# First group's rows of 18 small embedding tables looked up by one-hot matmul instead of gathered

### What is the reference?

```python
e = jnp.stack([tbl_f[ids[:, f]] for f in range(39)], axis=1)     # b, 39, 16
x0 = xk = e
outs = []
for W in (f0, f1, f2):                                           # 128 columns each
    z = jnp.einsum('bfd,bgd->bfgd', x0, xk).reshape(b, f * g, d)
    xk = jnp.einsum('bpd,pm->bmd', z, W)
    outs.append(xk)
z = jnp.sum(jnp.concatenate(outs, axis=1), axis=-1)              # b, 384
h = jnp.concatenate([z, dense_ctx], axis=1)
h = jnp.maximum(h @ W_top1 + b_top1, 0.0)
h = jnp.maximum(h @ W_top2 + b_top2, 0.0)
y = h @ W_top3
```

### Which lines change?

The 18 tables of 1000 or 1250 rows are loaded whole, as 125 partitions of 8 or 10 rows (`load_small`), into the place of w2, whose own load comes later. VectorE compares the ids of the first group with the row number each partition starts at, which gives one-hot rows; TensorE transposes them (5 turns of up to four), ScalarE copies them back, and TensorE multiplies them by the table blocks, three tables at a time (6 picks), which brings the 8 or 10 rows of the partition of each id. VectorE then masks the right row out and sums into `xg`. All of VectorE's part stands ahead of its split of w1. GpSimd gathers only the 21 large tables for the first group; the other seven groups gather all 39. The zero fill of `blk` moves from VectorE at the start to four pieces on ScalarE in the first group's loop. The second copy of w0 in `w0_twice` is cut to the rows that are read. Slots of layer 2, the MLP, the permutations and of some transfers move by up to four, most of them later.

```diff
...
 XR_ACT, XR_DVE = (2, 4, 6), (0, 1, 3, 5)
 FX = F + 1
+SMALL_ROWS, SMALL_PER = 125, 10
+PICK, TURN = 3, 4
 ALL_QUADS = GROUPS * QUADS
 HALF = D // 2
 XW = RPC * F + 1
...
-DT_SLOT = 19
-P2_SLOT = [29 + 4 * t for t in range(NBLK)]
-S2_SLOT, S2_PER_SLOT = 108, 1
-MLP1_SLOT = (153, 157, 161, 165)
-MLP2_SLOT = (170, 173)
-MLP3_SLOT = 176
+DT_SLOT = 21
+P2_SLOT = [29 + 15 * t // 4 for t in range(NBLK)]
+S2_SLOT, S2_PER_SLOT = 110, 1
+MLP1_SLOT = (156, 159, 162, 165)
+MLP2_SLOT = (171, 174)
+MLP3_SLOT = 179
 LATE = MLP3_SLOT + 2 - SLOTS
-XP_SLOT = [82 + 4 * q for q in range(QUADS)]
-XP_T_SLOT = (93, 105, 149, SLOTS + 25)
+XP_SLOT = [86 + 4 * q for q in range(QUADS)]
+XP_T_SLOT = (95, 105, 152, SLOTS + 25)
 XT_AFTER = 2
-LAST_HALF_SLOT, Y_SLOT, DENSE_SLOT, HALF_SLOT, BLOCKS_SLOT = 11, 21, 22, 96, 112
+LAST_HALF_SLOT, Y_SLOT, DENSE_SLOT, HALF_SLOT, BLOCKS_SLOT = 11, 23, 24, 96, 112
 GATHER_LAST, GATHER_FROM = 7, 10
+ZERO_SLOT = (52, 62, 72, 82)
 GATHER_TILES = GATHER_LAST + TILES - GATHER_FROM
...
         def sem(name):
             return ctx.enter_context(nc.semaphore(name))
+        small = sorted((f for f in range(F) if tables[f].shape[0] <= SMALL_ROWS * SMALL_PER), key=lambda f: tables[f].shape[0])
+        per = [tables[f].shape[0] // SMALL_ROWS for f in small]
+        assert all(tables[f].shape[0] == SMALL_ROWS * q for f, q in zip(small, per)) and len(small) % PICK == 0
+        assert all(len(set(per[k:k + PICK])) == 1 for k in range(0, len(small), PICK))
+        large = [f for f in range(F) if f not in small]
         ident = sb("ident", [P, P])
         v_hi = sb("v_hi", [RPC * F, CHUNKS, M], F32R)
...
         xr = p2[:].rearrange("g f m -> g (f m)")[:, 0:CHUNKS * TQ * RPC * F].rearrange("g (c d p) -> g c d p", c=CHUNKS, d=TQ)
         va, vb, vs = x2[0:RPC * F, 0:CHUNKS, :], x2[0:RPC * F, CHUNKS:2 * CHUNKS, :], x2r[0:RPC * F, 0:CHUNKS, :]
+        w2_flat, parts_flat, blk_flat = (t[:].rearrange(f"g {a} {b} -> g ({a} {b})") for t, a, b in
+                                         ((w2_sb, "f", "m"), (parts.rearrange("p a s m -> p a (s m)"), "a", "n"), (blk, "t", "n")))
+        widths = [q * D + 1 for q in per]
+        block_of = [w2_flat[0:SMALL_ROWS, sum(widths[:i]):sum(widths[:i + 1])] for i in range(len(small))]
+        def scratch(flat, sizes):
+            at, out = 0, []
+            for n in sizes:
+                out.append(flat[:, at:at + n])
+                at += n
+            return out
+        n_small = len(small)
+        onehot, ids_f, first_row, q_mask, picked_q, q_no, *row_nos = scratch(
+            parts_flat, (n_small * SMALL_ROWS, F, PICK, PICK * SMALL_PER, PICK * SMALL_PER * D, SMALL_PER) +
+            (SMALL_ROWS + 1,) * len(set(per)))
+        row_no = dict(zip(sorted(set(per)), row_nos))
+        not_before, onehot_t = scratch(blk_flat, (n_small * (SMALL_ROWS + 1), n_small * P))
+        onehot = onehot.rearrange("p (i r) -> p i r", r=SMALL_ROWS)
+        not_before = not_before.rearrange("p (i r) -> p i r", r=SMALL_ROWS + 1)
+        onehot_t = onehot_t[0:SMALL_ROWS]
         w0_twice = nc.dram_tensor("w0_twice", (2, F, 2 * F, M), FP32).ap()
         x0_rows = nc.dram_tensor("x0_rows", (P, D, FX), FP32).ap()
...
         ids_in = sem("ids_in")
         dense_in = sem("dense_in")
         gathered = sem("gathered")
+        small_in = [sem(f"small_in{k}") for k in range(len(small) // PICK)]
...
         x0_rows_in = sem("x0_rows_in")
         blk_in = sem("blk_in")
         rot_in = [sem(f"rot_in{c}") for c in range(CHUNKS)]
...
         y_copied = sem("y_copied")
         first_banks = (*u_ps, z_ps)
+        small_banks = (a_ps, z_ps, x1_ps, post_ps)
+        TURNS, PICKS = -(-n_small // TURN), n_small // PICK
+        PICK_STEPS = 2 + 2 * PICK
         block = ctx.enter_context(nc.Block())
...
                     product = (n - 2) * QSLOTS + (Z1_AT if n == 2 else Z_AT)[c]
                     if j * SLOTS + s == max(in_xt, product + 1):
                         yield n, c
+        def x0_is_gathered(eng, g):
+            eng.wait_ge(gathered, 16 * (F * (g + 1) - n_small))
+            if g == 0:
+                eng.wait_ge(pick_step, PICKS * PICK_STEPS)
+        def load_small(eng, which):
+            for i in which:
+                f, q = small[i], per[i]
+                eng.dma_start(block_of[i][:, 0:q * D], tables[f].rearrange("(r q) d -> r (q d)", q=q)).then_inc(small_in[i // PICK], 16)
         def xp_is_ready(eng, g, quads=QUADS):
...
         def _(sp):
             sp.dma_start(ids_all[:, 0, :], ids[0:P, :]).then_inc(ids0_in, 16)
             sp.dma_start(ident[:], c_ident).then_inc(ident_in, 16)
+            load_small(sp, range(0, n_small, 2))
             for mirrored in range(2):
                 src = w0.rearrange("(g f) m -> f g m" if mirrored else "(f g) m -> f g m", g=F)
-                for twice in range(2):
-                    sp.dma_start(w0_twice[mirrored, :, F * twice:F * (twice + 1), :], src).then_inc(w0_in, 16)
+                for first, n in ((0, F), (F, ROT - 1)):
+                    sp.dma_start(w0_twice[mirrored, :, first:first + n, :], src[:, 0:n, :]).then_inc(w0_in, 16)
             sp.wait_ge(w0_in, 16 * 4)
             for mirrored, dst in ((0, va), (1, vb)):
                 for r in range(RPC):
...
                                    ap=[[(2 * F + 1) * M, F], [RPC * M, n], [1, M]])
                     sp.dma_start(dst[F * r:F * (r + 1), 0:n, :], rows).then_inc(v_in, 16)
             sp.dma_start(ids_all[:, 1:GROUPS, :], ids[P:B, :].rearrange("(j p) f -> p j f", p=P)).then_inc(ids_in, 16)
-            sp.dma_start(w2_sb[:], w2.rearrange("(f g) m -> g f m", g=M)).then_inc(w2_in, 16)
             sp.wait_ge(zeroed, 3)
             sp.dma_start(wt1_sb[:, 0:3, :], wt1[0:3 * P, :].rearrange("(k p) n -> p k n", p=P)).then_inc(mlp_in, 16)
             sp.dma_start(wt1_sb[0:DENSE, 3, :], wt1[3 * P:3 * P + DENSE, :]).then_inc(mlp_in, 16)
...
             def blocks(g):
                 xp_is_ready(sp, g)
+                if g == 0:
+                    sp.wait_ge(blk_zeroed, len(ZERO_SLOT))
                 reach(sp, blk_in, BLK * 2 * 16 * g)
                 sp.dma_start(x0_rows, xp[:, g % 2, :, XW - FX:XW]).then_inc(x0_rows_in, 16)
                 sp.wait_ge(x0_rows_in, 16 * (g + 1))
...
             for c in range(CHUNKS):
                 rotate(1, c)
-            sp.wait_ge(blk_zeroed, 1)
+            sp.wait_ge(block_ready, PICKS)
+            sp.dma_start(w2_sb[:], w2.rearrange("(f g) m -> g f m", g=M)).then_inc(w2_in, 16)
             for j in range(GROUPS):
                 for s in range(SLOTS):
                     if s == LAST_HALF_SLOT and j > 0:
...
             def gathers(g, first, last):
                 if first == 0 and g > 0:
                     xp_is_ready(pool, g - 1)
-                for f in range(first, last):
+                for f in range(first, last) if g else large:
                     pool.indirect_dma_start(xg[:, D * f:D * (f + 1)], None, tables[f],
                                             bass.IndirectOffsetOnAxis(ap=ids_all[:, g, f:f + 1], axis=0)).then_inc(gathered, 16)
...
             def spread(n):
                 return min(F, -(-F * n // GATHER_TILES))
+            for q in row_no:
+                pool.iota(row_no[q], [[q, SMALL_ROWS + 1]], base=0, channel_multiplier=0,
+                          allow_small_or_imprecise_dtypes=True).then_inc(counted, 1)
+                i, n, w = per.index(q), per.count(q), q * D + 1
+                at = sum(widths[:i])
+                pool.iota(w2_flat[0:SMALL_ROWS, at:at + n * w].rearrange("p (i w) -> p i w", w=w)[:, :, w - 1], [[0, n]], base=0,
+                          channel_multiplier=q, allow_small_or_imprecise_dtypes=True).then_inc(counted, 1)
+            pool.iota(q_no, [[1, SMALL_PER]], base=0, channel_multiplier=0,
+                      allow_small_or_imprecise_dtypes=True).then_inc(counted, 1)
             pool.wait_ge(ids0_in, 16)
             gathers(0, 0, F)
-            pool.wait_ge(gathered, 16 * F)
+            x0_is_gathered(pool, 0)
             for q in range(1, QUADS):
                 permute_x0(pool.tensor_copy, 0, q).then_inc(xp0_ready, 1)
             pool.wait_ge(ids_in, 16)
...
                 for r in range(TQ):
                     last = pe.transpose(out[0:RPC * F, r * P:(r + 1) * P], xp[:, g % 2, q * TQ + r, 0:RPC * F], ident[:])
                 last.then_inc(xt_ready, 1)
+            def bank_is_seen(n):
+                if 0 <= n - len(small_banks) < TURNS:
+                    pe.wait_ge(onehot_copied, n - len(small_banks) + 1)
+                elif n >= len(small_banks):
+                    pe.wait_ge(pick_step, (n - len(small_banks) - TURNS) * PICK_STEPS + 2 + PICK)
+            def look_up():
+                pe.wait_ge(onehot_step, n_small + 2)
+                for n in range(TURNS):
+                    bank_is_seen(n)
+                    for k, i in enumerate(range(TURN * n, min(n_small, TURN * (n + 1)))):
```

(69 more changed lines are left out.)

### Where does the old version spend its time?

One profiled execution on the slowest core, in us unless ns is written; L12 is line 12 of the kernel. 1 busy time (PEld: TensorE's weight loads), 2 busy tenths in 40 slices (PEclk: granted clock), 3 DMA queues, 4 the chain that ended last, 5 costly groups with the idle time before them and its releaser, 6 DMA issues.

```text
span 1339.4 us, 22686 instructions
## 1 busy us (share of the span) xinstructions
PE 1255.2 (94%) x5973; PEld 1017.8 (76%) x5973; DVE 1146.2 (86%) x3615; ACT 808.7 (60%) x2493; POOL 990.8 (74%) x978
## 2 busy tenths in 40 slices
PE   0399999999999999999999999999999999999998
PEld 0267777767888788787888778887887878888886
DVE  4299999988889988998889988898899988899970
ACT  3156666666566755666566765667556665666543
POOL 7788788877888688886887878786888855555640
PEclk9999999999999999999999999999999999999999
DMA  8331132203222132212312132221312123120201
GB/s 254 87 88 52 32 90 56 61 19 83 61 55 52 20 87 56 63 37 46 86 43 59 25 83 59 53 57 20 88 54 62 39 44 85 40 55 25 36 1 16
DMA packets 106443, 77.89 MB, mean 58 GB/s; under 512 B 52535, under 2 KB 79161, under 8 KB 106237
## 3 DMA queue, kind: packets, MB, share of 16 engines
q1 hardware_dynamic: 95066, 71.31, 21.1%
q0 software_dynamic: 9984, 2.58, 2.1%
q10 hardware_dynamic: 1264, 2.56, 0.6%
HBM read 15.84 MB, written 5.74 MB: 16 GB/s over the span
## 4 chain that ended last, share of the span: by engine, by line
PE 75%; DVE 8%; POOL 8%; ACT 5%; issue 4%; DMA 0%; ACTq 0%; DVEq 0%; POOLq 0%
PE u_ps L525 50%; PE x_ps L500 9%; PE post_ps L553 5%; DVE parts L838 5%; PE post_ps L545 4%; POOL xg L420 4%; POOL parts L311 3%; PE post_ps L563 2%; ACT parts L728 2%; DVE z_ps L760 1%; PE post_ps L571 1%; DVE z_lo L751 1%; ACT xp L634 1%; PE post_ps L468 1%; PE u_ps L545 1%
## 5 line engine op out<-in xcount | busy, mean ns | idle before, releaser
L838 DVE SCALAR_TENSOR_TENSOR parts<-u_ps,xp,parts 128x128 f32<-128x128 f32 x2816 | 777.9, 343 | 66.8 <-PE u_ps L525 58.0
L728 ACT ACTIVATE parts<-u_ps,xp 128x128 f32<-128x128 f32 x1920 | 552.9, 373 | 385.8 <-PE u_ps L525 376.8
L311 POOL TENSOR_TENSOR parts<-parts 128x1024 f32<-128x1024 f32 x508 | 621.7, 1224 | 206.4 <-DVE parts L838 91.7
L525 PE MATMUL u_ps<-w_hi,x_hi 128*128 128x512 f32 (+1 forms) x1280 | 558.0, 436 | 9.1 <-DVE parts L838 5.5
L525 PE MATMUL u_ps<-w_hi,x_lo 128*128 128x512 f32 (+1 forms) x1280 | 496.1, 388 | 0.0
L525 PE MATMUL u_ps<-w_lo,x_hi 128*128 128x512 f32 (+1 forms) x1280 | 495.1, 387 | 0.0
L420 POOL DMA_INDIRECT xg<-tbl,ids_all x312 | 297.2, 952 | 90.5 <-issue 67.2
L525 PEld LDWEIGHTS u_ps<-w_hi,x_hi 128*128 128x128 f32 x1280 | 241.6, 189 | 76.2 <-DVE parts L838 27.3
L525 PEld LDWEIGHTS u_ps<-w_hi,x_lo 128*128 128x128 f32 x1280 | 240.2, 188 | 49.1
L525 PEld LDWEIGHTS u_ps<-w_lo,x_hi 128*128 128x128 f32 x1280 | 242.2, 189 | 39.6
L662 ACT ACTIVATE z_hi<-z_ps 117x512 fp32r<-117x512 f32 (+1 forms) x217 | 131.5, 606 | 65.9 <-DVE z_ps L760 61.8
(11 more groups left out here) (70 smaller groups left out, 586.9 us busy)
## 6 DMA issues: line engine op xcount, KB each, us to landing
x_rot<-xt SPq DMA_DIRECT2D x620, 78.0 KB
x2r<-x SPq DMA_DIRECT2D x256, 32.0 KB
xg<-tbl,ids_all POOLq DMA_INDIRECT x312
w_twice<-L_rec_f SPq DMA_DIRECT2D x4, 760.5 KB
x_rows<-xp SPq DMA_DIRECT2D x8, 320.0 KB, 3.9
blk<-x_rows SPq DMA_DIRECT2D x128, 20.0 KB
wt_sb<-W_top SPq DMA_DIRECT2D x1, 768.0 KB, 13.9
x<-w_twice SPq DMA_DIRECT2D x4, 136.5 KB
```

Source lines behind the costliest of these rows:

```text
L311: eng.tensor_tensor(s[:, to:to + count], s[:, to:to + count], s[:, of:of + count], ALU.add).then_inc(add_step, 1)
L525: last = pe.matmul(out, x1[:, q % 2, r * P:(r + 1) * P], w[:, cols], start=(k == 0), stop=(k == 2))
L728: act.activation(parts[:, i % 2, features_of(True, i, u) + k, :], u_ps[s % RING][:, k * M:(k + 1) * M], ACT.Copy, scale=xp[:, j % 2, i, f: ...
L838: dve.scalar_tensor_tensor(acc, prod, x0, acc, ALU.mult, ALU.add).then_inc(dve_part, 1)
```

### How fast was the old version?

| | |
|---|---|
| time, median of 3 | 1340.39 us (1339.99 to 1340.5) |
| the profiled execution's own time | 1341.19 us |
| its span in the profile | 1339.4 us |
| busy: PE, PEld | 1255.2 us (94%), 1017.8 us (76%) |
| busy: DVE, ACT, POOL | 1146.2 us (86%), 808.7 us (60%), 990.8 us (74%) |
| gathers (L420) | 312 instructions, 297.2 us busy, 952 ns each |
| granted TensorE clock, mean | 0.999 |

### What did the forecast say?

The prediction took the first group's gathers to hold up the start, with TensorE busy 154 of 161 us behind it; removing 18 gathers made the lookup and w1's split the chain: 1340.4 - 13.4 + 0.5 = 1327.5 us, range 1321.5 to 1333.

### What happened to the run time?

Run time went down by 1.8%.

The changed kernel takes 1316.06 us (median of 5, 1315.51 to 1316.82) against 1340.39 us before: 24.3 us less, ratio 0.9821, 95% interval 0.9807 to 0.9834. The profiled execution took 1316.82 us with a span of 1314.0 us.

The account below looks back on a forecast made before the run.

Parts of the forecast that it names:

- 13.4 us off the start: Start: permutation ends at about 40 instead of 53.9 us, less 0.5 us where v_lo stands beside it; 13.4 us off the path.
- 0.5 us back for zero fills: The 0.5 us added in the forecast sum; ScalarE's four fills in the first group were put at at most 1 us.
- The moved slots touch a loop in which TensorE idles little, 1 us either way.: Loop: moving the slots was to change the time by 1 us either way.
- The lookup sets the end of the start, and ScalarE's permutation of the rows ends at about 40 us.: Start: lookup ahead of VectorE's split of w1 becomes the chain; permutation ends at about 40 instead of 53.9 us.
- six picks of looked-up rows: Start, VectorE: each pick is copy, three masks, product and three reductions, about 2.0 us, ending at 28 us.
- the forecast's 1 ns a column: Start, VectorE: instruction estimate from the 128x512 and 117x128 forms, about 1 ns a column, 0.2 us for a small one.
- the forecast's own terms: Start: one-hots ready at 10 us, 18 transposes and copies to 15, then six picks of about 2.0 us, to 28.
- its own sum: Start after the picks: six split banks 7.5 us, sums of v 2, v_hi 1.5, permutation 1.0, ending at about 40.
- At most 1 us back: First group: four zero fills of 1280 columns on ScalarE, some 1.4 us each, cost at most 1 us.

### Why was the forecast wrong?

The forecast took 13.4 us off the start, gave 0.5 us back for zero fills, nothing for the moved slots, and counted nothing else; it came to 1327.5 us, and 1316.06 was measured. The work is followed here by ScalarE's copies of the layer-0 results, four a group and 32 in all (copies 0 to 31); the step from one to the next is how long a quarter of a group takes.

**Main cause.** The 24.3 us have three parts. The earlier start gives 11.2 us: the first layer-0 result is copied at 56.33 instead of 67.52 us. The moved slots, at which the transfers, layer 2 and the MLP stand in the loop, give 10: put alone into the kernel before they brought 1339.64 down to 1329.45 us, and with all of them put back the changed kernel took 1325.93 instead of 1316.06. The third is a stop of GpSimd that falls elsewhere because 18 gathers are gone: the step in which it fell is 3.3 us shorter with the old slots (40.9 to 37.6) and 2.3 with the new ones (40.6 to 38.3). These are about 24 us, nearly all of the measured gain. Of the 11.4 us by which the forecast missed, 10 are the slots, about 3 the stop and 0.5 the zero fills; 2.2 us less than forecast from the start go against them.

**"The moved slots touch a loop in which TensorE idles little, 1 us either way."** This step failed, and it is the largest miss. TensorE was busy 94% of the span, and in a steady group even 154.6 of 156.5 us, but of the 1.9 us in which it was idle the slots had made more than half; in the changed kernel 0.8 are left. The waits of the kernel before from 598.57 to 637.27 us, the third quarter of a steady group (us in total, times, longest us):

```profile
PEld post_ps L553 <- issue: 1.1, 1, 1.1
PEld post_ps L545 <- ACT p L673: 0.9, 1, 0.9
PEld u_ps L525 <- DVE parts L838: 0.7, 2, 0.5
PE post_ps L553 <- ACT xt L639: 0.7, 1, 0.7
...
PE post_ps L545 <- ACT p L673: 0.6, 1, 0.6
```

The longest of TensorE's own, with ScalarE's and then the weight loads' timeline of the same stretch:

```profile
612.40 1.03 ACT L634 ACTIVATE xp<-xg 128x468 f32<-128x468 f32 x1
613.32 0.45 ACT L673 ACTIVATE p<-post_ps 128x320 f32<-128x320 f32 x1
...
613.82 0.30 PEld L545 LDWEIGHTS post_ps<-blk,x2r 128*128 128x128 f32 x2 [0.89 <-ACT p L673]
```

A permutation of gathered rows, 1.03 us, stands ahead of the copy of a layer-2 block, the next block's matmul needs that copy's bank, and TensorE stands still until 613.82, 0.6 us. Some 20 us later layer 2's first matmul waits 0.7 us for the copy of the transpose before it. In the changed kernel the same quarter (581.16 to 616.17 us) has neither line and TensorE is busy all through; one small wait of its weight loads is left:

```profile
PEld u_ps L620 <- DVE parts L975: 0.3, 1, 0.3
```

A steady group takes 154.9 instead of 156.4 us. That is 7.5 us over the five groups from copy 8 to 28, and the group before them (copies 4 to 8) gives 2.8 more, seen against the changed kernel with all slots back.

Three groups of slots were put back one at a time in the changed kernel, and each brought back a wait of its own. With layer 2's start at 108 instead of 110 the 0.7 us wait for the transpose's copy returned and the kernel took 1322.00 us, 5.9 more. With the permutations from 82 instead of 86 TensorE waited 0.2 us for ScalarE to free a bank of layer 1, as it had before, and the kernel took 1320.13 us, 4.1 more. With the coarser step of the layer-2 blocks the 0.6 us wait for a block's copy returned and the kernel took 1327.42 us, 11.4 more; but it then also waited 1.6 us a group for the copy of the output y, at a place where neither kernel does. The three add up to 21 us where all slots together are worth 10, so they are not shares of it: a slot put back alone meets neighbours that it did not have before. How the 10 us divide over the slots, and what the later MLP slots do, is not settled.

**The lookup sets the end of the start, and ScalarE's permutation of the rows ends at about 40 us.** It ended at 43.9, and it was not the lookup that held it. The gathers did leave the chain, as the forecast said. But the forecast had VectorE's six picks of looked-up rows set the end of the split of w1, with the first banks staged by then. With the 18 table transfers issued ahead of it w1 landed at 28.7 and not at 16.9 us; ScalarE's ten banks, 1.04 us each, ran from there without a pause to 38.9, and VectorE waited 0.35 us for them at each of the last ones. VectorE's sums of v, the folded layer-0 weights, then waited 0.15 us more for a load of their own, which came at 39.7 (28.5 before). That the table transfers pushed both back is the likely reason, and no run took them away. The picks were mis-sized as well: they were put at 2.0 us and took 2.75. Three reductions of 160 columns took 1.08 us, where the forecast's 1 ns a column gives 0.5, and three masks of 8 or 10 columns 0.68. They ended at 31.4, not 28 (the forecast's own terms, 15 and six times 2.0, give 27). By its own sum 31.4 would lead to about 43.4 (an estimate), so the late picks alone would have cost nearly as much; in the trace they had slack. The estimate of 13.4 us became 10.0 at the permutation.

**What was gained behind it.** From the permutation's start to the first copy it took 14.6 us before and 13.3 after. The twelve transposes behind the first four took 3.08 us in the chain before and 2.60 after, and 2.60 or 2.61 in every kernel with the lookup. The first product took 1.71 and 1.12 us, but that differs between executions of the same start: 0.86 to 1.71 us among the kernels with the old start, and the same range among those with the new one. So 10.0 became 11.2, of which some 0.7 us is the luck of these two profiles.

**"At most 1 us back" for the zero fills.** No loss is to be seen: from copy 0 to 4 it takes 139.3 us with them and 140.2 before. They took 1.3 us each, about as forecast. ScalarE's busy time rose by 4 us in that stretch and TensorE did not wait for it.

**What the forecast did not look for.** GpSimd stood still for 3.5 us at 273 us in the kernel before, in the middle of a tile. Its sum came late, and the engines that free the banks waited for it (the stop, then the two waits, from GpSimd's, VectorE's and TensorE's timelines of the kernel before):

```profile
276.87 0.95 POOL L420 DMA_INDIRECT xg<-tbl,ids_all  x1 [3.52 <-DVE parts L838]
...
283.52 0.61 DVE L834 TENSOR_SCALAR parts<-u_ps,xp 128x128 f32<-128x128 f32 x2 [4.37 <-POOL x L319]
...
284.70 0.50 PE L525 MATMUL u_ps<-w_hi,x_hi 128*128 128x512 f32 x1 [1.64 <-DVE parts L838]
```

The profile puts the stop down to a VectorE instruction, but in the program this gather waits for none. The forecast left the stop out, and that it moved to a harmless place is luck. The step from copy 5 to 6, in which it fell, took 40.9 us. With the slots alone changed it stayed at 40.6 us; in every kernel with 18 gathers fewer ahead of it, also in the kernel before with 18 gathers of the second group left out and its start untouched, it is 37.6 to 38.3. In those the stop comes at about 345 to 357 us, where the steps keep their length. The rival reading, that zero fills or w2's later load made that step short, falls with the last of these kernels, which has neither. That kernel took 1333.91 us, 6.0 less than the kernel before: 3.3 in this step, and 2.2 in the step from copy 1 to 2, which the changed kernel does not gain.

### What carries over to other kernels?

A busy share of 99% on the engine that sets the time says that little is to be had in each period, and not in the whole kernel: 1.5 us less in a group of 156 came to 10 us here, nearly as much as the 11.2 us from the start. List the waits of the bounding engine in one steady period and look for waits for a copy placed one slot before its use, or behind a long neighbour; each can cost its length once per period. When a stage is taken off the start, price what takes its place with the duration of its smallest instructions and with the loads that its own transfers may push back.

### What did the hardware show that was not expected?

- GpSimd stands still for 3.1 to 3.5 us after exactly 113 gathers of 128 rows and again after 226, in every kernel that was traced: the first stop ends at 276 or 277 us with all gathers in place and at 345 to 357 us with 18 fewer ahead of it. What it does there was not found out. In the Trainium skill, "GPSIMD Engine Reference", section "When to use GPSIMD", it is a pair of GpSimd's own cores that generates the descriptors of a DMA issued through it. That the count goes by gathers and not by time agrees with that, but does not explain the number.
- The granted clock was not the whole story of TensorE's pace. Windows of the kernel before and of the changed one:

```profile
54.00:57.00 3.00, 2.98 (x11) 2.55 (x12) 3.00 (x4) 1.66 (x3) 2.20 (x3) 1.00 0.00 0
...
26.00:43.00 17.00, 0.58 (x3) 0.17 (x1) 13.24 (x33) 11.74 (x28) 7.45 (x8) 0.50 0.69 188
43.00:46.00 3.00, 1.95 (x9) 1.98 (x10) 2.44 (x10) 2.25 (x5) 1.33 (x1) 0.50 0.14 12
46.00:49.00 3.00, 3.00 (x14) 2.36 (x13) 2.29 (x4) 0.35 (x1) 2.22 (x3) 0.63 0.06 6
49.00:52.00 3.00, 3.00 (x18) 2.02 (x17) 1.38 (x2) 0.96 (x2) 2.25 (x3) 1.00 0.18 35
```

Before, with TensorE idle up to 54.0 us, the clock column reads 1.00 (2.4 GHz) at 54 to 57; in the changed kernel, after the lookup and 17 nearly idle us, it reads 0.50 (1.2 GHz) at 43 to 46. Yet the first four transposes took 1.18 and 1.17 us, and four of the same form took 0.44 us in the chain of the changed kernel at 48.94. The Trainium skill, "TensorE: Matmul & The Clock Gate", Part 1 on the HAM clock gate, has an idle TensorE at 1.2 GHz. The equal slow durations in both kernels agree with that, the column of the kernel before does not. So the changed kernel's mean clock of 0.990 against 0.999 before says nothing about its loop, where the windows of both kernels read 1.00. The column is best read together with a duration.

- One gather early in the kernels with the lookup took 3.1 us instead of 0.95 (at 7.50 us in the changed kernel). The table transfers ran then, but they also ran during later gathers of 0.94 us; VectorE's one long subtraction, 2.50 us from 7.28, overlaps just this gather. No run separates the two, as the gathers no longer set the end.
